# Block-masked key tiles of a decoder layer: filled by on-chip DMAs into zeroed tiles, in place of masked copies by ScalarE

**Profile.** The page is one execution under the profiler, slowest core; times in us unless marked ns, Lnnn a source line. Parts: engine busy times, 40 slices in busy tenths (PEclk is TensorE's granted clock), DMA queues, the critical chain, the costliest instruction groups (busy, mean ns, idle before and its releaser), DMA issues.

```text
span 135.9 us, 3519 instructions; the slowest of 8 cores (131.4 to 135.9 us)
## 1 busy us (share of the span) xinstructions
PE 117.7 (87%) x1311; PEld 99.8 (73%) x1311; DVE 101.9 (75%) x257; ACT 86.2 (63%) x182; POOL 60.9 (45%) x93
## 2 busy tenths in 40 slices
PE   7976987799875998779898899999985999999961
PEld 2325975697754886667677697999975999999940
DVE  0366799997789856789998875779898478777721
ACT  3063896775997673189649566756694467566640
POOL 8354539690048320339500200467623465666650
PEclk9996899658999655899999968999997799999997
DMA  4899910000000005300000000000000000100001
GB/s 61 191 288 336 344 62 0 0 5 0 10 0 5 0 5 197 133 0 5 0 0 0 7 0 0 0 5 0 2 5 0 0 0 0 43 2 0 0 0 39
DMA packets 2416, 5.92 MB, mean 44 GB/s; under 512 B 224, under 2 KB 1632, under 8 KB 2016
## 3 DMA queue, kind: packets, MB, share of 16 engines
q1 hardware_dynamic: 2400, 5.71, 14.0%
HBM read 5.45 MB, written 0.26 MB: 42 GB/s over the span
## 4 chain that ended last, share of the span: by engine, by line
PE 54%; DVE 26%; issue 5%; ACT 4%; DMA 3%; POOL 2%; SPq 2%; POOLq 1%; ACTq 0%; DVEq 0%
PE bank L1075 12%; PE bank L1077 11%; PE bank L1076 11%; DVE expf L781 4%; PE bank L1081 4%; DMA att<-att_in 3%; DVE negm L835 3%; PE bank L1313 3%; PE bank L1247 3%; PE bank L1227 2%; DVE xn L765 2%; PE bank L1140 2%; PE bank L1178 2%; PE bank L1158 1%; DVE phi L788 1%
## 5 line engine op out<-in xcount | busy, mean ns | idle before, releaser
L566 ACT ACTIVATE phi<-bank,rt 128x256 f32<-128x256 f32 x34 | 16.1, 474 | 12.4 <-PE bank L1077 12.4
L432 POOL TENSOR_TENSOR KS<-expf,HMK 128x256 fp32r<-128x256 f32 x18 | 13.2, 736 | 19.8 <-ACT HMK L577 19.8
L432 POOL TENSOR_TENSOR KS<-expf,HC 128x256 fp32r<-128x256 f32 x16 | 11.9, 743 | 9.7 <-ACT HC L577 9.6
L899 DVE SCALAR_TENSOR_TENSOR upm<-bank,rt,phi 128x256 f32<-128x256 f32 x22 | 10.6, 483 | 4.7 <-ACT phi L566 4.7
L1075 PE MATMUL bank<-XTH,CH 128*128 128x256 f32 x32 | 11.4, 357 | 2.4 <-DVE phi L788 1.1
L835 DVE TENSOR_REDUCE negm<-bank 128x4 f32<-128x512 f32 x16 | 10.3, 682 | 2.0 <-PE bank L1227 2.0
L546 ACT ACTIVATE PT<-bank 128x512 f32<-128x512 f32 x16 | 8.8, 598 | 3.9 <-PE bank L1247 3.9
L522 ACT ACTIVATE KB<-KS,xat 128x512 fp32r<-128x512 f32 x16 | 10.7, 714 | 0.6 <-DVE KS L821 0.6
L909 DVE TENSOR_TENSOR expf<-upm,bank 128x256 f32<-128x256 f32 x22 | 9.3, 422 | 2.3
L1075 PE MATMUL bank<-XTH,GATE 128*128 128x256 f32 x34 | 11.0, 322 | 0.0
L406 POOL TENSOR_TENSOR GATE<-raw_gate,GATE 128x384 fp32r<-128x384 f32 (+1 forms) x6 | 6.5, 1094 | 9.0 <-ACT GATE L588 9.0
(11 more groups left out here) (176 smaller groups left out, 384.6 us busy)
## 6 DMA issues: line engine op xcount, KB each, us to landing
raw_gate<-gate_in SPq DMA_DIRECT2D x1, 1088.0 KB, 11.0
raw_up<-up_in SPq DMA_DIRECT2D x1, 1088.0 KB, 13.6
raw_gate<-down_in SPq DMA_DIRECT2D x1, 1088.0 KB, 5.8
xat<-xat_in SPq DMA_DIRECT2D x1, 775.5 KB, 7.6
fold<-fold_in SPq DMA_DIRECT2D x2, 192.0 KB, 4.3
X<-x_in SPq DMA_DIRECT2D x2, 128.0 KB, 3.6
ctxT<-ctx_in SPq DMA_DIRECT2D x1, 256.0 KB, 8.5
out<-XB SPq DMA_DIRECT2D x2, 128.0 KB, 1.8
```

Of the source, the lines that this page charges most:

```text
L432: pool.tensor_tensor(HL[n % 4], hid[n % 4], HH[n % 4].bitcast(F32), ALU.subtract).then_inc(f_hl, 1)
L566: act.activation(silu[n % 3], gu_bank[n % 2][:, 0:LW], ACT.Silu, bias=of(rt, RT, "gate_b")[:, u:u + 1]).then_inc(f_s, 1)
L899: dve.scalar_tensor_tensor(out=dst, in0=gu_bank[n % 2][:, LW:2 * LW], scalar=of(rt, RT, "up_b")[:, u:u + 1], in1=silu[n % 3], op0=ALU.add, ...
```

**Timings so far.**

| | before |
|---|---|
| median of 2 runs | 136.72 us (135.83 to 137.62) |
| the profiled execution's own time | 137.66 us |
| its span, slowest core | 135.9 us (cores: 131.4 to 135.9) |
| PE, DVE busy | 117.7 us (87%), 101.9 us (75%) |
| ACT, POOL busy | 86.2 us (63%), 60.9 us (45%) |
| chain that ended last | PE 54%, DVE 26%, issue 5%, ACT 4%, DMA 3% |
| mean granted TensorE clock, slowest core | 0.893 (cores 0.893 to 0.957) |

**Computes.**

```python
x = x + attn(layernorm(x))                       # elu feature maps, blocks of 32
# cross attention: 16 heads of width 8
qh = (q @ Wq + bq).reshape(B, LQ, 16, 8).transpose(0, 2, 1, 3)
kh = (k @ Wk + bk).reshape(B, LKV, 16, 8).transpose(0, 2, 1, 3)
scores = jnp.einsum('bhqd,bhkd->bhqk', qh, kh) / np.sqrt(8)
attn = jax.nn.softmax(scores, axis=-1)
...
x = x + moe(layernorm(x))                        # 32 experts, top 8, one shared
```

**Modification.** VectorE fills the four KB tiles with zeros at the head of its queue. Once a group's split keys KS are written, SyncE issues four DMAs for it, one for each head's 32 partitions, that copy those rows into their block of KB, in pieces of 128 words. The copies by ScalarE and the mask columns that they used are gone. SyncE's load of the down weights comes after the 16 DMAs in its queue. There is a semaphore for each group where there was one for all.

```diff
--- before.py
+++ after.py
@@ -54,8 +54,7 @@
 XAT = {"wq": (0, STACK), "wk": (STACK, STACK), "wv": (2 * STACK, D), "wo": (2 * STACK + D, D),
        "bo": (2 * STACK + 2 * D, D), "bv": (2 * STACK + 3 * D, P), "bq": (2 * STACK + 4 * D, XG),
        "bk": (2 * STACK + 4 * D + XG, XG), "lo_q": (2 * STACK + 4 * D + 2 * XG, 1),
-       "lo_k": (2 * STACK + 4 * D + 2 * XG + 1, 1), "lo_c": (2 * STACK + 4 * D + 2 * XG + 2, 1),
-       "head": (2 * STACK + 4 * D + 2 * XG + 3, 4)}
+       "lo_k": (2 * STACK + 4 * D + 2 * XG + 1, 1), "lo_c": (2 * STACK + 4 * D + 2 * XG + 2, 1)}
 RT = {"wr": (0, E), "br": (E, E), "gate_b": (2 * E, NU), "up_b": (2 * E + NU, NU), "down_b": (2 * E + 2 * NU, 1),
       "bd": (2 * E + 2 * NU + 1, D)}
 
@@ -271,7 +270,8 @@
         k_ps = sem("k_ps")
         k_hm = sem("k_hm")
         k_split = sem("k_split")
-        kb_done = sem("kb_done")
+        set_kb = sem("set_kb")
+        kb_done = sems("kb_done", XG)
         v_ps = sem("v_ps")
         v_ok = sem("v_ok")
         q_ps = sem("q_ps")
@@ -334,11 +334,19 @@
             sp.dma_start(att[:, :], att_in).then_inc(ld_att, 16)
             sp.dma_start(xat[:, :], xat_in).then_inc(ld_xat, 16)
             sp.dma_start(ctxT[:, :], ctx_in).then_inc(ld_ctx, 16)
-            for i, (dst, src) in enumerate(((raw_gate, gate_in), (raw_up, up_in), (raw_down, down_in))):
-                if i == 2:
-                    sp.dma_start(rt[:, :], rt_in).then_inc(ld_rt, 16)
-                    sp.wait_ge(gate_lo, len(CHUNKS))
-                sp.dma_start(dst[:, :, :], src).then_inc(ld_raw[i], 16)
+            sp.dma_start(raw_gate[:, :, :], gate_in).then_inc(ld_raw[0], 16)
+            sp.dma_start(raw_up[:, :, :], up_in).then_inc(ld_raw[1], 16)
+            sp.dma_start(rt[:, :], rt_in).then_inc(ld_rt, 16)
+            for gi in range(XG):
+                if gi == 0:
+                    sp.wait_ge(set_kb, XG)
+                sp.wait_ge(k_split, gi + 1)
+                for j in range(4):
+                    rows = slice(32 * j, 32 * j + 32)
+                    sp.dma_start(KB[gi][rows, :, j, :].bitcast(F32), KS[gi % 2][rows, :].bitcast(F32).rearrange("p (b k) -> p b k", k=P)
+                                 ).then_inc(kb_done[gi], 16)
+            sp.wait_ge(gate_lo, len(CHUNKS))
+            sp.dma_start(raw_down[:, :, :], down_in).then_inc(ld_raw[2], 16)
             for l in range(LANES):
                 sp.wait_ge(f_o[l], 1)
                 sp.dma_start(out_tiles[l], OST[l][:, :, :]).then_inc(st_y, 16)
@@ -516,12 +524,6 @@
                 act.activation(HMK[:, :], proj_bank[:, :], ACT.Identity, scale=of(xat, XAT, "lo_k"),
                                bias=bkm[:, gi:gi + 1]).then_inc(k_hm, 1)
 
-            def keys_block(gi, j):
-
-                act.wait_ge(k_split, gi + 1)
-                act.activation(KB[gi][:, :, j, :], KS[gi % 2][:, :].bitcast(F32).rearrange("p (b k) -> p b k", k=P),
-                               ACT.Copy, scale=of(xat, XAT, "head")[:, j:j + 1]).then_inc(kb_done, 1)
-
             def values_x():
                 act.wait_ge(v_ps, 1)
                 act.wait_ge(set_v2, 3)
@@ -648,40 +650,24 @@
             features(6)
             scores_out(0, 0)
             gate_split_hi(4)
-            keys_block(0, 0)
             features(7)
-            keys_block(0, 1)
-            keys_block(0, 2)
             keys_hi(1)
-            keys_block(0, 3)
             features(8)
             features(9)
-            keys_block(1, 0)
             scores_out(0, 1)
             keys_hi(2)
-            keys_block(1, 1)
             features(10)
-            keys_block(1, 2)
-            keys_block(1, 3)
             normed_out(0, 0)
-            keys_block(2, 0)
-            keys_block(2, 1)
             features(11)
             features(12)
             keys_hi(3)
             features(13)
-            keys_block(2, 2)
-            keys_block(2, 3)
-            keys_block(3, 0)
             features(14)
             norm_hi(0, 1)
             values_x()
             scores_out(1, 0)
             features(15)
             queries_hi(0)
-            keys_block(3, 1)
-            keys_block(3, 2)
-            keys_block(3, 3)
             scores_out(1, 1)
             gate_split_hi(5)
             queries_hi(1)
@@ -814,10 +800,13 @@
                 dve.wait_ge(o_xb[l], k + 1)
                 dve.tensor_tensor(X[l][:, :, :], lane_tiles(l), XB[l][:, :, :], ALU.add).then_inc(x_new[l], 1)
 
+            def key_zeros(gi):
+                dve.memset(KB[gi][:, :, :, :].bitcast(F32), 0.0).then_inc(set_kb, 1)
+
             def keys(gi):
                 dve.wait_ge(k_hm, gi + 1)
                 if gi >= 2:
-                    dve.wait_ge(kb_done, 4 * (gi - 1))
+                    dve.wait_ge(kb_done[gi - 2], 64)
                 dve.scalar_tensor_tensor(out=KS[gi % 2][:, :], in0=proj_bank[:, :],
                                          scalar=of(xat, XAT, "bk")[:, gi:gi + 1], in1=HMK[:, :].bitcast(F32),
                                          op0=ALU.add, op1=ALU.subtract).then_inc(k_split, 1)
@@ -943,6 +932,8 @@
                 weigh(n)
 
 
+            for gi in range(XG):
+                key_zeros(gi)
             moments(0, 0)
             norm(0, 0)
             moments(1, 0)
@@ -1218,7 +1209,7 @@
             def scores_by_query(q):
                 l, gi = divmod(q, XG)
                 pe.wait_ge(q_split, q + 1)
-                pe.wait_ge(kb_done, 4 * (gi + 1))
+                pe.wait_ge(kb_done[gi], 64)
                 if q == 0:
                     pe.wait_ge(a_phi, LANES * AH)
                 for b in range(NB):
@@ -1521,7 +1512,7 @@
         "wv": np.tile(a["L0_xattn_Wv"], (2, 1)), "wo": a["L0_xattn_Wo"][place], "bo": bias_rows(a["L0_xattn_bo"]),
         "bv": np.broadcast_to(a["L0_xattn_bv"][place][:, None], (D, P)), "bq": stacked_bias(a["L0_xattn_bq"], 0.0),
         "bk": stacked_bias(a["L0_xattn_bk"], 1.0), "lo_q": mask(kind == 2), "lo_k": mask(kind == 1),
-        "lo_c": mask(row >= CW), "head": mask(row[:, None] // 32 == np.arange(4)[None, :])})
+        "lo_c": mask(row >= CW)})
 
 
     def paired(w, shared):
```

**Predicted.** VectorE's chain was taken to set the start, and VectorE, about 83% busy, to limit the middle's gain. 136.7 + 2.3 (start) - 1.1 (middle) = 137.9, about 138.0 us, range 135.4 to 140.8.

**Outcome.** New time over old: 1.0254, so slower.

| | before | after |
|---|---|---|
| median of the runs timed together | 137.75 us (10 runs) | 140.55 us (11 runs) |
| ratio after / before | | 1.0254, 95% interval 1.018 to 1.0329 |
| profiled execution's time, span of its slowest core | 137.66, 135.9 us | 139.18, 137.4 us |
| VectorE, ScalarE busy | 101.9, 86.2 us | 106.7, 76.6 us |

The changed kernel is 2.5% slower: about 3.5 us. The ratio compares only executions that were not in the chip's slower state, which is why it is larger than that of the medians, which are 2.8 us apart.

A forecast was written before the change was run, and what follows sets the result against it.

The forecast's parts named there:

- the fills' cost: Head of VectorE's queue: a zero fill costs about 2.2 us; four end near 9.3 us if VectorE starts at about 0.7.
- the first delay: Start, VectorE's chain from the moments to XTL: nothing can run sooner, XTL near 15.4 us, 3.5 us late.
- the strongest way to the other side: Start: fills run at double rate, end near 5 us and hide in waits; about 135.6 us in all; no chance of its own.
- the cap escapes GpSimd: First cap, starting near 17.8 us, mostly escapes GpSimd's WXL, which ran from 12.97 for 2.65 us; returns about 1.2 us.
- what stands between VectorE and the first feature: Start: only VectorE's chain was followed, to XTL near 15.4 us and a cap near 17.8; no delay on TensorE was counted.
- the start's net loss: Start: 3.5 us late at XTL, less about 1.2 returned at the first cap, a loss of 2.3 us.
- the gain of 1.1 us in the middle: 25 to 49 us: ScalarE loses 10.7 us of copies, VectorE waits for it only 0.8 + 0.6 us; 1.1 us gained.

**Why the prediction was wrong.**

**The main cause of the outcome.** The four zero fills at the head of VectorE's queue push the kernel's first phi (VectorE's first attention feature) from 16.2 to 19.9 us (medians of eight cores), and nothing later gives that back by more than a part: the last silu (ScalarE's last activation of the experts) is at 129.7 instead of 126.8. With the fills alone added to the kernel before, first phi was at 19.9 as well and the last silu at 130.0, and the time was 1.7% above before (1.0 to 2.5%). With the changed kernel's fills moved to where VectorE and ScalarE were idle, the 16 DMAs kept and the copies gone, the time was that of before (ratio 1.0039, interval 0.9983 to 1.0095). The whole change cost 2.5% (1.8 to 3.3%).

**Nearly right: the fills' cost and the first delay.** The forecast gave 2.2 us for a fill, starting near 0.7 and ending near 9.3, and XTL (VectorE's last step before the first feature matmul) near 15.4, 3.5 us late. The fills start 2.14 us apart, the first at 1.22, and the moments, VectorE's first work, start at 9.33. So the four took 8.1 us and not 8.6, from a start 0.5 us later: two errors cancelled, which was luck. XTL ended at 15.78 instead of 11.95, 3.8 us late, so 0.3 us of the loss was missing here. The double rate of VectorE's cap, its operation on an exponential (0.41 us for 512 columns), was the strongest way to the other side; it does not hold for this zero fill. The Trainium skill, "VectorE: DVE Perf Modes", section "Zero memsets can be issued as uint32 (trn2)", says that a memset takes one cycle for each element whatever its type. As an estimate from that rule and the 0.96 GHz of the same page's section "Specifications", 2048 words would take 2.13 us; the measured 2.14 agrees.

**Right in size, partly by luck: the cap escapes GpSimd.** In the kernel before, the first cap ran beside WXL, GpSimd's low part of the cross attention's weights (12.97 us for 2.65 us), and took 1.59 us. The forecast moved the cap to 17.8, left WXL where it was, ending 2.2 us ahead of it, and counted 1.2 us back. The cap did take 0.44 us, which returned 1.15. But WXL had moved too, to 16.68 until 19.34, and the cap, at 19.18, only just missed it. The margin was never large: with the delay on TensorE described next taken away, WXL ended at 17.68 and the cap started at 18.15; with 18 extra matmuls that kept TensorE busy, the cap came at 17.48, WXL ran until 18.15, and the cap took 0.95 us.

**Wrong: what stands between VectorE and the first feature.** The forecast let the features begin when XTL was ready and followed VectorE's chain only. TensorE's queue is in order too, and it has the last folded-weight products behind the first lane's transposes, which wait for VectorE's norm. They had run in the shadow of loads (7.42 to 9.4 us); now they ran from 12.84 to 16.6 us, at the lower granted clock (0.50, the 1.2 GHz level), after TensorE had stood for 4.16 us: 3.78 us for work that had taken 1.98. The first feature matmul started at 16.88, not 15.8. With these products put ahead of the transposes it started at 15.83, first phi moved from 19.87 to 18.82 and the time from 140.55 to 139.43 us, though the intervals of the two overlap. So of the start's net loss, forecast at 2.3 us and measured as 3.7, about 1.1 us is this term and 0.3 the later XTL. It could be read in the profile before: the rows of the products and the transposes interleave at 5 to 9.4 us.

**Wrong: the gain of 1.1 us in the middle.** It was most of VectorE's waits for ScalarE between 25 and 50 us, 1.4 us in all: 0.8 us for HMK (the masked keys from which VectorE makes the split keys) and 0.6 us for an exponential. But ScalarE's own timeline in the kernel before shows what it did ahead of those two instructions:

```profile
31.41 0.60 ACT L487 ACTIVATE expf<-bank 128x512 f32<-128x512 f32 x1 [0.68 <-PE bank L1077]
...
33.74 0.78 ACT L516 ACTIVATE HMK<-bank,bkm,xat 128x512 fp32r<-128x512 f32 x1 [0.21 <-PE bank L1190]
```

Both began after ScalarE itself had sat idle for TensorE, so no copy stood right before them. Without the copies VectorE's wait for HMK is as long, and its waits for exponentials are longer, 25 to 55 us (the same stage runs some 5 us later after):

```profile
DVE expf L767 <- ACT expf L495: 2.4, 3, 1.5
DVE KS L810 <- ACT HMK L524: 0.8, 1, 0.8
```

The time freed went into ScalarE's own waits for TensorE. In the kernel before its longest ones of 25 to 50 us were 1.5 for V (the values) and 1.2 for HMK. After, 25 to 55 us (1.9, 3.1 and 2.3 for the three in 25 to 50 us alone):

```profile
ACT PT L505 <- PE bank L1131: 3.4, 2, 1.9
ACT HMK L524 <- PE bank L1181: 3.1, 3, 1.5
ACT expf L495 <- PE bank L1068: 2.8, 3, 1.6
```

Two kernels that differ only in whether ScalarE's copies or the DMAs fill the tiles, both with the fills in front, had their last silu at 130.0 and 129.7: 0.3 us, not 1.1. By the times the one that keeps the copies is, if anything, the faster (1.7% above before against 2.5%), with intervals that overlap.

The traces also tell what the length of this stage, first to last phi, goes with. For each core, in us:

| mean granted clock from first to last phi | before | after |
|---|---|---|
| 0.95 to 0.97 | 29.3, 29.3, 30.0, 30.1, 30.3 | 30.4, 30.6 |
| 0.76 to 0.86 | 31.0, 32.6, 32.9 | 32.1, 32.2, 32.2, 32.4, 32.9, 33.1 |

At neither clock is the stage shorter without the copies, beyond the spread of the cores.

**The sum.** The forecast was +2.3 - 1.1 = +1.2 us. By the milestones it is +3.7 at the first phi, then 5.6 at the last phi, and 2.9 at the last silu, and by the times about 3.5 us (2.5% of 137.75). The forecast of 138.0 us started from the two times then known, median 136.72; with ten, the kernel before has 137.75.

**What stays open.** Between first and last phi the kernels with the fills in front took about 2 us longer than before (32.2 and 32.4 us against 30.3), and they made up about 2.6 us between there and the last silu. By the table above these 2 us go with TensorE's clock: in this stage five of the eight cores had 0.95 or more before, two after, and none (0.80 to 0.81) with the fills alone. From there on it is the other way round: three cores of the kernel before had 0.91 and took 82 us to the last silu, while those with 0.98 or 0.99, before and after, took 77.5 to 79.0. That is read from cores side by side and not shown by an experiment, and why the later start moves the low stretches stays open. Keeping TensorE busy at the start raised its clock from 0.50 to 1.00 there and gained nothing in the end: the slowest core then had 0.54 at 45 to 60 us. The cost of the 16 DMAs was not measured without the removal of the copies: the two together lie inside the interval of the kernel with hidden fills, from 0.2% faster to 0.9% slower.

**What to carry to other kernels.**

Work put at the head of an in-order queue delays everything behind it on every engine that waits for it; a fill that needs no input belongs in the wait for the first load, and only as much of it as that wait holds (one of 2.14 us here, not four). Before counting a wait for an engine as removable, look at what that engine did just before: if it had itself been idle for a third one, as here, taking work from it gives little or nothing. When a delay is said to get an operation past a rival on another engine, move the rival too. And follow a delay through the queue of each engine behind it, because work that ran in a shadow may now run in the open.

**What the runs showed of the hardware that was not expected.**

- VectorE's fill of 128x2048 words has a record of 1.76 us, but the next one starts 2.14 us after it. GpSimd's fill of the same shape has records of 1.8 us (1.81 in the kernel before, two in a row 3.55).
- GpSimd can hold a VectorE operation for more than one of its own instructions: with two of the fills put behind WXL on GpSimd, the cap of 0.44 us took 4.83 us on the slowest core, across the rest of WXL and both fills. The Trainium skill, "SBUF — State Buffer", section "Who interferes with whom", says that VectorE in a mode that uses both ports and GpSimd exclude each other for a whole instruction, and lists tensor_scalar among the operations that can use such a mode. The trace agrees, and shows that the wait need not end between GpSimd's instructions: on six cores it lasted through both fills, on two it ended between them. ScalarE's two fills, by contrast, took 3.71 us together, and beside them VectorE's moments started at 3.41 us against 3.36 and took 0.49 us as before.
- A recorded granted clock of 1.00 does not by itself mean fast matmuls: with the 18 extra ones, these took 5.78 us on one core and 4.06 on another, and four folded-weight products just ahead 3.78 and 1.98 us, all with 1.00 on record. The 3.78 us is what the same kind of products took at a recorded 0.50 in the changed kernel.
